# One-column weights for the filler matmuls of attention, and the softmax bias evicted by VectorE

### What does this kernel compute?

```python
xn = layernorm(x)                                # x: (4, 4096, 1024) float32
x  = x + attn(xn) + ffn(xn)

# attn: differential attention, 2*16 heads of 32 for q and k, 16 heads of 64 for v
aw = softmax((xn @ Wq.T) * 32**-0.5 @ (xn @ Wk.T).T)   # per head
aw = aw.reshape(b, 16, 2, t, t)
aw = aw[:, :, 0] - lam * aw[:, :, 1]
attn = aw @ v;  attn = rmsnorm(attn) * g * (1 - LAMBDA_INIT);  attn @ Wo.T

# ffn: 1024 -> 4096 -> 4096 -> 4096 -> 1024
h = silu(x@w1)*(x@w2); h = gelu(h@h1); h = gelu(h@h2); h @ w3
```

### Which lines change?

The filler matmul takes a column of ones (`maskp`, 128x1) as its weights in place of the 128x128 identity, and writes one partition of its PSUM region in place of 128. It streams the same 512 columns of `xn_own`. The two bias columns of each group are copied out of PSUM by VectorE in place of ScalarE, and the waits on `bias_gp` name VectorE's semaphore.

```diff
@@ -500,21 +500,21 @@
                         pb, ones128f, smll[:, col:col + 1],
                         start=True, stop=True),
                         waits=[(sv, m_mh_v), (sv, m_evac_prev), (sg, m_init),
-                               (sa, bias_a.get(0, 0))],
+                               (sv, bias_a.get(0, 0))],
                         incs=[(st, 1)])
                     mt = st.n
-                    prog.do("scalar", lambda e, p=p_: e.activation(
-                        bias_gp[:, p:p + 1], pb, AF.Copy),
+                    prog.do("vector", lambda e, p=p_: e.tensor_copy(
+                        bias_gp[:, p:p + 1], pb),
                         waits=[(st, mt)] + marks.pop("biastap", []))
-                    bias_a[p_] = sa.n
+                    bias_a[p_] = sv.n
...
                 def emit_warm():
                     prog.do("tensor", lambda e: e.matmul(
-                        pwarm, identb, xn_own[:, 0:512],
+                        pwarm[0:1, :], maskp, xn_own[:, 0:512],
                         start=True, stop=True),
                         waits=[(sv, marks.get("stat_v", 0)), (sa, m_xn_a),
                                (sg, m_init)])
@@ -552,7 +552,7 @@
                                 w0 = []
                                 if e_i == 0:
                                     w0 = [(sa, mk_exp.get(kp, 0)),
-                                          (sa, m_bias_a), (sv, m_vgt_v)]
+                                          (sv, m_bias_a), (sv, m_vgt_v)]
```

More of the change, by code:

```diff
@@ L502, in build @@
                         waits=[(sv, m_mh_v), (sv, m_evac_prev), (sg, m_init),
-                               (sa, bias_a.get(0, 0))],
+                               (sv, bias_a.get(0, 0))],
                         incs=[(st, 1)])
                     mt = st.n
-                    prog.do("scalar", lambda e, p=p_: e.activation(
-                        bias_gp[:, p:p + 1], pb, AF.Copy),
+                    prog.do("vector", lambda e, p=p_: e.tensor_copy(
+                        bias_gp[:, p:p + 1], pb),
                         waits=[(st, mt)] + marks.pop("biastap", []))
-                    bias_a[p_] = sa.n
+                    bias_a[p_] = sv.n
                 if "bias" in taps and g == 0:
                     mkb = sdma.issue(lambda e: e.dma_start(
-                        taps["bias"], bias_gp), waits=[(sa, bias_a[1])])
+                        taps["bias"], bias_gp), waits=[(sv, bias_a[1])])
                     marks["biastap"] = [mkb]
```

### Where does the old version spend its time?

How to read it: one execution, slowest core, us unless ns; L and a number is a source line. 1 busy time by engine, 2 the same in 40 slices (tenths; PEclk the granted TensorE clock), 3 DMA queues, 4 the chain that set the end, 5 groups by cost and what they waited for, 6 DMA issues and landing times.

```text
span 6614.8 us, 71119 instructions; the slowest of 8 cores (6553.9 to 6614.8 us)
## 1 busy us (share of the span) xinstructions
PE 5932.3 (90%) x25639; PEld 2286.4 (35%) x26144; DVE 1531.3 (23%) x2062; ACT 2792.3 (42%) x2888; POOL 171.1 (3%) x325
## 2 busy tenths in 40 slices
PE   2699899898898998998998989999999899999997
PEld 1232233223232332332332334444444344444443
DVE  7423323333333233333323331000000110000001
ACT  3377487576674774775766741100000010000000
POOL 0000000000000000000000001000000010000000
PEclk9899899899898998998998999999999899989898
DMA  2100000000000000000000014444444444334343
GB/s 85 31 1 1 7 1 7 1 1 7 1 1 7 1 1 7 1 6 8 1 1 1 1 55 79 87 77 77 74 76 89 96 77 86 70 67 74 69 81 88
DMA packets 76596, 247.95 MB, mean 37 GB/s; under 512 B 8608, under 2 KB 25056, under 8 KB 57824
## 3 DMA queue, kind: packets, MB, share of 16 engines
q0 software_dynamic: 44000, 193.03, 16.7%
q1 hardware_dynamic: 32256, 50.35, 2.4%
HBM read 419.50 MB, written 16.78 MB: 66 GB/s over the span
## 4 chain that ended last, share of the span: by engine, by line
PE 76%; DVE 15%; ACT 4%; issue 3%; DVEq 0%; DMA 0%; ACTq 0%; SPq 0%; POOLq 0%
PE pM L910 28%; PE psS L516 12%; PE psO L532 5%; PE psO L536 5%; PE psA L391 4%; PE psA L558 4%; PE psB L558 4%; PE pM L982 4%; PE pM L843 3%; PE pM L856 3%; DVE rows L606 3%; DVE rows L615 3%; ACT e L572 2%; DVE smll L479 2%; ACT rows L653 1%
## 5 line engine op out<-in xcount | busy, mean ns | idle before, releaser
L910 PE MATMUL pM<-a,hbT 128*128 128x512 bf16 x8028 | 1819.9, 388 | 18.4 <-DVE a L875 6.1
L516 PE MATMUL psS<-xn_own,identb 128*128 128x512 bf16 x3848 | 1524.6, 396 | 0.0
L572 ACT ACTIVATE e<-psA,bias_gp 128x1024 bf16<-128x1024 f32 x1024 | 1140.9, 1114 | 368.6 <-PE psA L558 344.6
L572 ACT ACTIVATE e<-psB,bias_gp 128x1024 bf16<-128x1024 f32 x1024 | 1141.0, 1114 | 266.8 <-PE psB L558 241.5
L910 PEld LDWEIGHTS pM<-a,hbT 128*128 128x128 bf16 x8192 | 815.4, 100 | 1022.9 <-issue 207.1
L532 PE MATMUL psO<-e,vgt 128*65 128x512 bf16 x2048 | 800.5, 391 | 66.0 <-DVE o1s L596 48.4
L536 PE MATMUL psO<-e,vgt 128*65 128x512 bf16 x2048 | 798.7, 390 | 0.0
L516 PEld LDWEIGHTS psS<-xn_own,identb 128*128 128x128 bf16 x4096 | 402.0, 98 | 736.0 <-issue 552.5
L1007 DVE TENSOR_TENSOR f3s<-f3s,asld 128x1024 f32<-128x1024 f32 x16 | 19.6, 1226 | 2099.4 <-ACT f3s L1001 2099.4
L558 PE MATMUL psA<-qg,kg 32*128 32x512 bf16 x2048 | 408.1, 395 | 56.2 <-ACT e L572 44.3
L923 ACT ACTIVATE a<-pM,h2ss 128x1024 bf16<-128x1024 f32 x64 | 71.3, 1114 | 845.3 <-PE pM L910 818.4
(11 more groups left out here) (122 smaller groups left out, 3212.9 us busy)
## 6 DMA issues: line engine op xcount, KB each, us to landing
hbT<-h POOLq DMA_DIRECT2D x128, 1024.0 KB, 8.0
w12b<-w POOLq DMA_DIRECT2D x128, 256.0 KB, 5.1
ph0x<-x SPq DMA_DIRECT2D x32, 512.0 KB, 3.2
hbT<-w POOLq DMA_DIRECT2D x16, 1024.0 KB, 8.0
xldp<-x SPq DMA_DIRECT2D x128, 64.0 KB, 2.1
asld<-attn_scr SPq DMA_DIRECT2D x16, 512.0 KB, 5.5
out<-outT SPq DMA_DIRECT2D x16, 512.0 KB, 3.0
attn_scr<-wosb SPq DMA_DIRECT2D x16, 256.0 KB, 2.5
```

The source lines that it names most:

```text
L516: prog.do("tensor", lambda e: e.matmul(pwarm, identb, xn_own[:, 0:512], start=True, stop=True), waits=[(sv, marks.get("stat_v", 0)), (sa, ...
L572: e.activation(e01[kp3], Sps, AF.Exp, bias=bias_gp[:, p:p + 1]),
L910: ic=ic, hc=hc, srcap=srcap: e.matmul(pp[:, 512 * hc:512 * (hc + 1)], w[:, 128 * ic:128 * (ic + 1)], srcap[:, TCH * ic + 512 * hc: TCH * i ...
```

### What were the times without the change?

| | before |
|---|---|
| time, median of 5 runs | 6586.54 us (6558.81 to 7026.99) |
| the profiled execution's own time | 6616.37 us |
| its span, slowest core (core 6) | 6614.8 us |
| spans of the cores | 6553.9 to 6614.8 us |
| TensorE busy | 5932.3 us (90%) |
| TensorE weight loads | 2286.4 us (35%) |
| ScalarE busy | 2792.3 us (42%) |
| VectorE busy | 1531.3 us (23%) |
| exponential on ScalarE (L572) | 2048 x 1114 ns |
| filler matmuls (L516) | 4096 loads; 3848 of the matmuls are recorded |
| bias evictions on ScalarE (L506) | 16 x 171 ns |
| granted clock, steady steps, 1760 to 1780 us | 1.00 |
| granted clock, 1786 to 1790 us, after a pause of TensorE | 0.57 |
| granted clock, feed-forward part, 4500 to 4700 us | 1.00 |

### What was expected?

TensorE's order, not ScalarE, was taken to pace attention; 20 us from filler loads plus 2 us from bias copies took 22 us off 6586.5 us, about 6565 us, put at 6568 us, between 6525 and 6770.

### Did it help?

The kernel now needs 3.0% more time.

| | before | after |
|---|---|---|
| time, median | 6584.85 us | 6769.07 us |
| after / before | | 1.0295, 95% interval 1.0274 to 1.0315 |
| span of the profiled execution, slowest core | 6614.8 us | 6767.6 us |
| last filler matmul starts | 3883.7 us | 4091.6 us |
| from there to the end of the span | 2731 us | 2676 us |

What follows compares the result with a forecast made beforehand.

Steps and rivals of the forecast that it cites:

- The filler behind the value matmuls hides its load and gives nothing: In each attention step, the filler after the value matmuls already has its load hidden, so narrowing it saves 0 us.
- the open loads: In attention, one-column fillers leave two more loads open per step, 0.1 us each: 205 us, 6790 us; slower overall 0.30.
- The count of steps: Attention was taken to have 1024 key steps, each saving about 0.02 us: 20 us.
- the bias move: Moving 16 bias evictions of 171 ns from ScalarE to VectorE gives at most 2.7 us, counted as 2 us.
- The gain of 0.02 us behind the scores: In attention, the filler after the score matmuls has an open load; one column shortens it by about 0.02 us per step.
- The clock rival: A filler with one busy column may hold the clock less well; half-clock steps cost far more; slower overall 0.30.
- less switching in the array would raise the clock: On TensorE, less switching in the array could leave the clock a little higher; no size given.

### Why was the prediction wrong?

The filler is a matmul whose result nobody reads; two of them stand in each key step of attention. The cause of the slowdown is that a filler with a narrow weight tile, between matmuls with wider ones, no longer lets weight loads run ahead: two more loads per step stand open, its own behind the value matmuls and that of the value matmul behind it, and the step grows from 1.29 to 1.485 us. Only the column count has to change for it: with 65 columns the step is 1.30 us, with 64 it is 1.54 us. Between two one-column fillers in a row the load is hidden and costs almost nothing.

- **"The filler behind the value matmuls hides its load and gives nothing": this step failed.** The prediction priced the narrow filler by its shorter load alone, and took its neighbours' overlap as unchanged. Value matmul to filler took 0.21 us with wide weights and takes 0.31 us with one column; filler to value matmul went from 0.23 to 0.30 us. The second value matmul came another 0.025 us later behind the first. The prediction had the open loads as its rival. The rows it read, 0.31 us on both sides of a 64x1 matmul, changed rows and columns at once and couldn't tell them apart. Each alone is enough: the columns by the step from 65 to 64, the rows by the 64x1 matmul followed by a 128x1 filler after the change, still 0.31 us apart. The Trainium skill, "TensorEngine Tiling (Array Packing)", section "Key Properties", says that changing the tiling mode drains TensorE, and its "Available Configurations" lists column widths of 128, 64 and 32. The edge between 65 and 64 columns agrees with it, if the width of the weights decides the mode; that is a reading, which no run here shows.
- **The count of steps was wrong.** The prediction took 1024 steps; there are 2048 (two groups of 1024 exponentials, 4096 fillers at two a step). Its price for the rival, 205 us, is near the measured 209 us by accident: 2048 steps of 0.195 us are 399 us, and about half came back. That 6769 us still falls just inside the stated range, which ends at 6770, is luck too.
- **Where half came back.** Four items follow, all from the traces of the changed kernel and of the one with the bias move alone. First, TensorE's wait for two VectorE reciprocals once a block (a block is one head's 512 queries, 32 key steps) fell from 91.3 to 36.6 us: the slower steps reach the waiting matmul later, while VectorE's chain takes as long as ever. Second, the clock: 38 of the 56 such pauses were followed by a stretch of 3 to 7 us at 1.2 GHz (in the kernel before, granted clock 0.57 from 1786 to 1790 us behind one). After the change the stretches inside the blocks are gone but for one; low-clock time in attention fell from 503 to 372 us, worth half of 131, or 65 us. Third, the score matmuls' wait for the exponential fell from 43 to 4 us; that ScalarE has more slack in a longer step is the likely reason. Fourth, the three small matmuls of each of 64 blocks already opened the load of the filler behind them, so in 192 places one open load is not new: 192 x 0.09 = 17 us. The sum is 399 - 55 - 65 - 39 - 17 = 223 us, and with 4 us less wait of the value matmuls for VectorE's copy out of PSUM, 219 us, against 209 us. About 10 us are left open. The two waits after the change, for the reciprocals and for the exponential (total us, times, longest us), which were 91.3 and 43.0 us before it:

```profile
PE psS L620 <- DVE rows L615: 36.6, 48, 1.1
PE psA L558 <- ACT e L572: 4.2, 9, 0.5
```

- **That account was tested.** With the pieces that wait for the reciprocals issued two key tiles later in both kernels, the wide filler took 6392.7 us and the one-column filler 6729.4 us: 337 us apart in place of 210. So of the 190 us given back 127, two thirds, hung on that wait and the low clock behind it. The same sum for this pair is 399 - 38 - 4 - 17 = 340 us, and about 12 us more for some 25 us of low clock that the one-column kernel has in excess: about 352 us, 15 us over what was measured.
- **The gain of 0.02 us behind the scores** hardly showed: the load fell from 96 to 79 ns, but from the scores to the filler it takes 0.31 to 0.32 us where it took 0.32.
- **The bias move** was rightly taken as nothing that counts: alone it took 6557.2 us at best against 6558.1 us.
- **The clock rival fell**, by which a filler with one busy column would hold the clock less well. In attention after the change the low clock stands at the eight group starts, as it did before, and in one stretch of 7 us elsewhere; the steady steps between ran at a granted clock of 1.00, as from 2000 to 2080 us:

```profile
2000.00:2080.00 80.00, 76.73 (x309) 20.15 (x308) 26.48 (x25) 57.97 (x53) 0.00 (x0) 1.00 0.00 1
```

The number ahead of the last two is the clock. The kernel's mean clock rose, 0.949 to 0.961. The stretches behind the pauses account for that; that less switching in the array would raise the clock, as the prediction held possible, no run here shows.

### What carries over to other kernels?

In a stage that TensorE's order paces, read the distance between the starts of neighbouring matmuls and keep their weight tiles in one shape. Here a narrower weight tile did not make the matmul cheaper, and it opened the load on both sides of it. Count the steps from the number of instructions in the rows before multiplying a price per step. When one engine slows down, look for waits that it used to reach too early: here removing such a wait directly, by issuing the waiting matmul two key tiles later, brought the wide kernel from 6559 to 6393 us, 2.5%.

### What did the runs show of the hardware that was not expected?

- A hidden load depends on the column width of its neighbours with a sharp edge: 65 against 65 hides (0.21 us), 64 against 65 doesn't (0.31 us), with 128 rows on both sides. Weights of 128 and of 65 columns hide each other's loads (0.21 and 0.23 us). A change of rows alone, 64x1 to 128x1, leaves the load open too (0.31 us).
- The time of a load does not follow the column count: with 128 rows, one column took 79 ns, 64 columns 106 ns, 65 columns 108 ns and 128 columns 96 ns.
- A pause of TensorE, mostly 1.7 us, once in 56 of the 64 blocks cost, with the low clock after it, 166 us over the kernel, of which only 91 us show as a wait. In the changed kernel 47 pauses of 0.75 us had no low clock behind them; one of 1.1 us had.
